# A graph network on one core: order of the first stage's TensorE work, and where the first layer's bias is added

## The diff under test

The first weight has a semaphore of its own (`s_w_first`), and it alone is turned at the start; the other five are turned after the second batch's products, into another bank. The products that pick and sum the edge counts are written earlier in TensorE's order. The two products per batch that laid the bias into the product's buffer are left out, so `xl` of the first layer has no bias in it; `bl + br` goes into `xr`'s row, and `bl + bias` is added in the third stage as the column of the activation that applies the relu. The column comes by two more loads, and the sums of the biases move to a later place on VectorE.

```diff
--- before.py
+++ after.py
@@ -161,6 +161,7 @@
     t.att_bias = [sb(f"att_bias{i}", [P, 3, P]) for i in range(2)]
     t.att_cols = [sb(f"att_cols{i}", [P, 3]) for i in range(2)]
     t.att_bsum = [sb(f"att_bsum{i}", [P, 1]) for i in range(2)]
+    t.skip_col = sb("skip_col", [P, 2])
     t.hT = sb("hT", [P, WINDOWS, P])
     t.b1_row = sb("b1_row", [P, D])
     t.self_score = [sb(f"self_score{i}", [P, WINDOWS]) for i in range(2)]
@@ -277,11 +278,14 @@
         s_lists = sem("s_lists")
         s_copy = sem("s_copy")
         s_x = [sem(f"s_x{b}") for b in range(NBATCH)]
+        s_w_first = sem("s_w_first")
         s_w = sem("s_w")
+        s_cols = sem("s_cols")
         s_dve = sem("s_dve")
         s_wturn = sem("s_wturn")
         s_wt = sem("s_wt")
-        s_bias = sem("s_bias")
+        s_wturn_first = sem("s_wturn_first")
+        s_wt_first = sem("s_wt_first")
         s_chosen = sem("s_chosen")
         s_picked = sem("s_picked")
         s_below = sem("s_below")
@@ -344,6 +348,9 @@
                 sp.dma_start(t.src_all[0:EDGE0].rearrange("(p j) -> p j", p=P), spread[:, 0:1]).then_inc(s_lists, 16)
                 sp.dma_start(t.dst_all[EDGE0 + EDGES:].rearrange("(p j) -> p j", p=P), far[:, :]).then_inc(s_lists, 16)
                 sp.dma_start(t.src_all[EDGE0 + EDGES:].rearrange("(p j) -> p j", p=P), spread[:, :]).then_inc(s_lists, 16)
+                Wl, bl, Wr, br, Wres, bias, att = layers[0]
+                for k, v in enumerate((bl, bias)):
+                    sp.dma_start(t.skip_col[:, k:k + 1], v.rearrange("(p o) -> p o", o=1)).then_inc(s_cols, 16)
                 sp.dma_start(t.ew_all[0:EDGES].rearrange("(p j) -> p j", p=P // 4),
                              edge_weight.rearrange("(p j) -> p j", p=P // 4)).then_inc(s_copy, 16)
                 sp.dma_start(t.ea4_all[0:EDGES * 4].rearrange("(p j) -> p j", p=P // 4),
@@ -354,6 +361,7 @@
                     sp.dma_start(a[k * EDGES:].rearrange("(p j) -> p j", p=P), zeros[:, 0:k * TAIL // P]).then_inc(s_copy, 16)
                 sp.dma_start(t.slab_equi[TILES], zeros[:, 0:2 * D]).then_inc(s_copy, 16)
                 sp.wait_ge(s_copy, 16 * 7)
+                sp.wait_ge(s_cols, 32)
 
             @block.vector
             def _(dve):
@@ -386,12 +394,6 @@
                 step(last_below)
                 step(dve.tensor_tensor(below[:, 0:1], below[:, 0:1], below[:, 1:2], ALU.add))
                 dve.tensor_scalar(spread_below[:, :], t.ident[0:CUTS, 0:CUTS], below[:, 0:1], None, ALU.mult).then_inc(s_below, 1)
-
-                dve.wait_ge(s_w, 16 * 18)
-                for i in range(2):
-                    step(dve.tensor_tensor(t.att_bias[i][:, 0, :], t.att_bias[i][:, 0, :], t.att_bias[i][:, 2, :], ALU.add))
-                    dve.tensor_tensor(t.att_bias[i][:, 1, :], t.att_bias[i][:, 1, :], t.att_bias[i][:, 2, :], ALU.subtract)
-                    dve.tensor_tensor(t.att_bsum[i][:, :], t.att_cols[i][:, 0:1], t.att_cols[i][:, 1:2], ALU.add).then_inc(s_bias, 1)
 
                 dve.wait_ge(s_total, 1)
                 dve.memset(first[:, 0:1], 0.0)
@@ -450,6 +452,14 @@
                 dve.tensor_copy(t.window_row[:, :], wrow[0:1, :])
                 step(dve.tensor_tensor(t.same[:, 1:], wrow[:, 1:], wrow[:, 0:TABLE - 1], ALU.is_equal))
                 step(dve.tensor_scalar(t.newwin[:, :], t.same[:, :], -1.0, BIG, ALU.add, ALU.mult))
+                dve.wait_ge(s_w, 16 * 17)
+                step(dve.tensor_tensor(t.att_bias[1][:, 0, :], t.att_bias[1][:, 0, :], t.att_bias[1][:, 2, :], ALU.add))
+                dve.tensor_tensor(t.att_bias[1][:, 1, :], t.att_bias[1][:, 1, :], t.att_bias[1][:, 2, :], ALU.subtract)
+                dve.tensor_tensor(t.att_bias[0][:, 1, :], t.att_bias[0][:, 0, :], t.att_bias[0][:, 1, :], ALU.add)
+                dve.wait_ge(s_cols, 32)
+                step(dve.tensor_tensor(t.skip_col[:, 0:1], t.skip_col[:, 0:1], t.skip_col[:, 1:2], ALU.add))
+                for i in range(2):
+                    dve.tensor_tensor(t.att_bsum[i][:, :], t.att_cols[i][:, 0:1], t.att_cols[i][:, 1:2], ALU.add)
                 for b in range(BLOCKS):
                     dve.wait_ge(s_table_turn, b + 1)
                     dve.tensor_copy(t.src[:, b * P:(b + 1) * P], weights[:, b % 2, 0:P]).then_inc(s_src_taken, 1)
@@ -462,7 +472,7 @@
             def _(act):
                 for i, (Wl, bl, Wr, br, Wres, bias, att) in enumerate(layers):
                     for k, m in enumerate((Wl, Wr, Wres)):
-                        act.dma_start(W[:, i, k, :], m).then_inc(s_w, 16)
+                        act.dma_start(W[:, i, k, :], m).then_inc(s_w if i + k else s_w_first, 16)
                     for k, v in enumerate((bl, br, bias)):
                         act.dma_start(t.att_bias[i][:, k, :], row(v)).then_inc(s_w, 16)
                     for k, v in enumerate((bl, br, att)):
@@ -484,16 +494,18 @@
                     act.activation(t.dstrel[:, b * P:(b + 1) * P], bank[:, b % 2, P:2 * P], ACT.Copy)
                     act.activation(t.lastrel[:, b * P:(b + 1) * P], bank[:, b % 2, 2 * P:3 * P], ACT.Copy).then_inc(s_table_taken, 1)
 
-                act.wait_ge(s_wturn, 1)
-                for i in range(2):
-                    last_copy = act.activation(t.att_wt[i][:, :, :].rearrange("k m n -> k (m n)"), weights[:, i, 0:3 * P], ACT.Copy)
-                last_copy.then_inc(s_wt, 1)
+                act.wait_ge(s_wturn_first, 1)
+                act.activation(t.att_wt[0][:, 0, :], weights[:, 0, 0:P], ACT.Copy).then_inc(s_wt_first, 1)
                 copies(0)
                 copies(1)
-                taken(0)
-                for b in range(2, NBATCH):
-                    copies(b)
-                    taken(b - 1)
+                for b in range(NBATCH - 1):
+                    taken(b)
+                    if b + 2 < NBATCH:
+                        copies(b + 2)
+                    if b == 1:
+                        act.wait_ge(s_wturn, 1)
+                        act.activation(t.att_wt[0][:, 1:3, :].rearrange("k m n -> k (m n)"), bank[:, 0, 0:2 * P], ACT.Copy)
+                        act.activation(t.att_wt[1][:, :, :].rearrange("k m n -> k (m n)"), bank[:, 1, 0:3 * P], ACT.Copy).then_inc(s_wt, 1)
                     if b == 3:
                         act.wait_ge(s_window_row, 1)
                         act.activation(wrow[:, 0:512], weights[:, 0, :], ACT.Copy)
@@ -520,12 +532,9 @@
                 def products(b):
                     pe.wait_ge(s_ht, b + 1)
                     wait(pe, s_xl, b)
-                    for c, n in ((0, 4), (1, 3)):
-                        pe.matmul(prod[:, c, 0:n * P], t.ones[0:1, :], bcast_mid(t.att_bias[0][0:1, 0, :], n),
-                                  start=True, stop=False, skip_group_check=True)
                     for w in range(BATCH):
                         last_prod = pe.matmul(prod[:, w // 4, (w % 4) * P:(w % 4 + 1) * P], t.hT[:, b * BATCH + w, :], t.att_wt[0][:, 0, :],
-                                              start=False, stop=True, skip_group_check=True)
+                                              start=True, stop=True)
                     last_prod.then_inc(s_prod, 1)
 
                 def tables(b):
@@ -538,35 +547,40 @@
                         last_turn = pe.transpose(bank[:, b % 2, k * P:(k + 1) * P], table[:, b, k, :], t.ident[:, :])
                     last_turn.then_inc(s_table_turn, 1)
 
-                pe.wait_ge(s_w, 16 * 18)
+                pe.wait_ge(s_w_first, 16)
                 pe.wait_ge(s_dve, 2)
-                for i in range(2):
-                    for k in range(3):
-                        last_turn = pe.transpose(weights[:, i, k * P:(k + 1) * P], W[:, i, k, :], t.ident[:, :])
-                last_turn.then_inc(s_wturn, 1)
+                pe.transpose(weights[:, 0, 0:P], W[:, 0, 0, :], t.ident[:, :]).then_inc(s_wturn_first, 1)
                 turn(0)
                 pe.wait_ge(s_chosen, 1)
                 for h in range(2):
                     last_pick = pe.matmul(bank[0:CUTS, h, 0:HALF], chosen[:, :], dst_b[:, h * HALF:(h + 1) * HALF], start=True, stop=True)
                 last_pick.then_inc(s_picked, 1)
-                pe.wait_ge(s_wt, 1)
-                pe.wait_ge(s_bias, 1)
+                turn(1)
+                pe.wait_ge(s_wt_first, 1)
                 products(0)
-                turn(1)
                 pe.wait_ge(s_below, 1)
                 pe.matmul(weights[:, 0, 0:CUTS], t.ones[0:COUNT_P, :], whole[:, :], start=True, stop=False)
                 pe.matmul(weights[:, 0, 0:CUTS], t.ones[0:CUTS, :], spread_below[:, :], start=False, stop=True).then_inc(s_total, 1)
+                turn(2)
                 products(1)
-                turn(2)
+                pe.wait_ge(s_w, 16 * 17)
+                for i, k in ((0, 1), (0, 2), (1, 0), (1, 1), (1, 2)):
+                    place = k if i else k - 1
```

(22 more changed lines are left out.)

## What the kernel has to compute

```python
def gatv2_layer(x, Wl, bl, Wr, br, att, Wres, bias, src, dst):
    xl = x @ Wl.T + bl
    xr = x @ Wr.T + br
    m = jax.nn.leaky_relu(xl[src] + xr[dst], NEG_SLOPE)
    e = m @ att
    emax = jax.ops.segment_max(e, dst, num_segments=N)
    ex = jnp.exp(e - emax[dst])
    denom = jax.ops.segment_sum(ex, dst, num_segments=N)
    alpha = ex / denom[dst]
    out = jax.ops.segment_sum(alpha[:, None] * xl[src], dst, num_segments=N)
    return out + x @ Wres.T + bias
...
h = gatv2_layer(emb, l1_Wl, l1_bl, l1_Wr, l1_br, l1_att, l1_Wres, l1_bias, src, dst)
h = jax.nn.relu(h)
out = gatv2_layer(h, l2_Wl, l2_bl, l2_Wr, l2_br, l2_att, l2_Wres, l2_bias, src, dst)
```

## The kernel as it stood

| | before |
|---|---|
| median of 3 runs | 6029.96 us (6029.05 to 6032.52) |
| the profiled execution's own time | 6028.41 us |
| its span in the profile | 6026.5 us |
| TensorE busy | 4532.5 us (75%) |
| VectorE busy | 4085.1 us (68%) |
| GpSimd busy | 4192.8 us (70%) |
| ScalarE busy | 2611.3 us (43%) |

### Its profile

The page is one execution under the profiler, slowest core; times in us unless marked ns, Lnnn a source line. Parts: engine busy times, 40 slices in busy tenths (PEclk is TensorE's granted clock), DMA queues, the critical chain, the costliest instruction groups (busy, mean ns, idle before and its releaser), DMA issues. The chain is left out here.

```text
span 6026.5 us, 136154 instructions
## 1 busy us (share of the span) xinstructions
PE 4532.5 (75%) x27746; PEld 3669.4 (61%) x27746; DVE 4085.1 (68%) x15331; ACT 2611.3 (43%) x7056; POOL 4192.8 (70%) x4752
## 2 busy tenths in 40 slices
PE   7888888768888887699999878988888734444443
PEld 5777777657777776477777765666666533333332
DVE  3777777657777776499898975877777644444444
ACT  1666666526666665322222226877788610000003
POOL 3677777637777775577777755777777567777774
PEclk7999999979999999899999988999999955555556
DMA  5777777757777776599888863555555534444442
GB/s 153 183 185 184 184 184 184 171 170 190 184 184 184 185 184 169 153 224 217 211 211 210 212 154 97 161 156 155 155 159 156 152 92 106 105 106 107 106 106 69
DMA packets 1330263, 972.70 MB, mean 161 GB/s; under 512 B 178237, under 2 KB 1258557, under 8 KB 1329962
## 3 DMA queue, kind: packets, MB, share of 16 engines
q1 hardware_dynamic: 751834, 445.80, 27.1%
q0 software_dynamic: 139056, 288.54, 21.9%
q10 hardware_dynamic: 439216, 236.72, 16.0%
HBM read 601.41 MB, written 375.05 MB: 162 GB/s over the span
## 5 line engine op out<-in xcount | busy, mean ns | idle before, releaser
L584 POOL DMA_INDIRECT as_rows<-xl,src x1664 | 1579.9, 949 | 619.2 <-issue 505.3
L584 POOL DMA_INDIRECT es_rows<-sv,src x832 | 816.5, 981 | 253.5 <-issue 252.9
L584 POOL DMA_INDIRECT ms_rows<-ha,src x832 | 795.6, 956 | 273.6 <-issue 251.2
L584 POOL DMA_INDIRECT ns_rows<-xd,src x832 | 789.9, 949 | 262.9 <-issue 253.2
L1049 PE MATMUL as_banks<-ident,as_rows 128*128 128x128 f32 x3328 | 677.5, 285 | 308.7 <-DMA as_rows<-xl,src 301.9
L2336 PE MATMUL ns_total<-ns_rows,ns_pick 128*128 128x129 f32 x1664 | 430.1, 439 | 637.4 <-DMA ns_rows<-xd,src 572.0
L2336 PEld LDWEIGHTS ns_total<-ns_rows,ns_pick 128*128 128x128 f32 x1664 | 372.6, 329 | 694.9 <-DVE ns_pick L2348 457.5
L1049 PEld LDWEIGHTS as_banks<-ident,as_rows 128*128 128x128 f32 x3328 | 507.2, 192 | 375.6 <-issue 363.8
L1050 PE MATMUL as_banks<-as_hot_t,as_xr 128*128 128x128 f32 x3328 | 647.7, 277 | 0.0
L2348 DVE TENSOR_SCALAR ns_pick<-iota_f,dstrel 128x128 f32<-128x128 f32 x832 | 263.4, 318 | 562.7 <-PE ns_total L2336 562.7
L1110 DVE SCALAR_TENSOR_TENSOR as_leaky<-as_banks,as_leaky 128x512 f32<-128x512 f32 x416 | 287.7, 692 | 478.4 <-ACT as_leaky L988 430.2
(11 more groups left out here) (385 smaller groups left out, 10578.0 us busy)
## 6 DMA issues: line engine op xcount, KB each, us to landing
slab_att<-as_acc ACTq DMA_DIRECT2D x416, 260.0 KB
as_xr<-xr SPq DMA_DIRECT2D x1664, 64.0 KB
slab_equi<-es_acc SPq DMA_DIRECT2D x208, 512.0 KB
slab_max<-ms_acc ACTq DMA_DIRECT2D x208, 258.0 KB
slab_norm<-ns_acc SPq DMA_DIRECT2D x208, 258.0 KB
as_dst_row<-dst_rows SPq DMA_DIRECT2D x416, 128.0 KB
ms_hb<-hb SPq DMA_DIRECT2D x832, 64.0 KB
as_rows<-xl,src POOLq DMA_INDIRECT x1664
```

What stands on the lines that cost most here:

```text
L584: pool.indirect_dma_start(out=rows[:, q, j, 0:width], out_offset=None, in_=table, in_offset=bass.IndirectOffsetOnAxis(ap=t.src[:, n:n + 1] ...
```

## Expected

The prediction took the first stage to be bound by TensorE's order of work. Bias products (20.8 us) plus an earlier start (7.5 us) made 28.3 us, ending the stage near 68 us and giving 6002 us, range 5992 to 6015.

## Measured

About level: a run takes 0.22% less time than it did.

The changed kernel takes 6019.75 us (median of 11 runs, 6006.55 to 6026.74) against 6029.96 us before (also 11 runs, 6017.83 to 6040.73). The ratio is 0.9978, 95% interval 0.9968 to 0.9987: some 13 us less (8 to 19), outside the forecast's 15 to 38. The profiled execution took 6015.9 us, its span is 6014.0 us.

A forecast was written before the change was run, and what follows sets the result against it.

The forecast's parts named there:

- the 28.3 of the forecast: First stage: the sum of 20.8 us from the removed bias products and 7.5 us from the earlier start.
- the 68 us that was forecast: First stage: its predicted end, near 68 us, where the next stage had started at 96.58 us.
- The bias products, 20.8 us of TensorE's chain, come back whole.: First stage, TensorE: removing the bias products that begin every batch should return all their 11.7 + 9.1 = 20.8 us.
- The first batch starts some 7.5 us sooner.: First stage's start: one weight no longer waits for other loads; ScalarE's readiness at 18.7 us limits the gain to some 7.5 us.
- The counts come 12 us sooner, so gathers and tables stay off the path or nearly so.: First stage: the count chain, whose sum reached VectorE at 38.77 us, comes some 12 us sooner, keeping gathers and tables off the path.
- The copies as a floor near 57 us.: First stage: big copies of edge data, done near 57 us, make a gain over 37 us unlikely.
- More slices at a lower clock of TensorE.: Later stages' sweeps: one more 151 us slice at 7 tenths, not 9, costs up to 30 us; time 6032 us.
- The relu's column adds no instruction in the third stage.: Third stage: applying the bias as the relu's column was claimed to add no instruction.

## Review

### Why the prediction was too large

The main cause: the changed first stage is no longer ended by TensorE's batches but by the other chain, that of edge lists, gathers and index tables, and that chain did not get shorter: VectorE was through with the tables and the window row at 67.55 us, before the change at 67.15. Its gathers wait for the lists until 40 us and then share the DMA engines with 5 MB of bulk copies. The stage's end came 17.4 us sooner (96.58 to 79.14 us), not the 28.3 of the forecast, and 4.3 us of that are lost again in the opening of the second stage. With the bulk copies moved out of the stage it ended at 70.11 us, 26.5 us sooner, close to the 68 us that was forecast, and the whole kernel took 0.9968 of the time before (0.9956 to 0.9980), against 0.9978 (0.9968 to 0.9987) for the change alone; as the intervals overlap, the gain of those 9.0 us is shown for the stage and not for the whole time.

Not all of the 9.0 us are shown to be the copies'. The lists landed 4.2 us sooner in that run (36.19 us for 40.35), and in four kernels that leave the copies in place they landed anywhere between 37.8 and 40.4 us. The cleaner run holds the copies back until the gathers have landed: the lists came 1.0 us sooner and VectorE's work behind the tables 6.0 us sooner, so some 5 us are the copies' alone. What makes the lists land so late stays open.

- *The bias products, 20.8 us of TensorE's chain, come back whole.* On TensorE they came back with more: from the first batch to the sixth batch's end it needed 49.3 us before (29.73 to 79.02) and 19.5 us after (21.43 to 40.97), as the products also ran faster (mean 408 ns, then 311) and waited less for ScalarE. But what TensorE saved beyond the tables' chain it then stood idle for: 15.1 and 11.1 us. With the bias products alone left out (and the bias added nowhere) the stage ended 15.2 us sooner, not 20.8, as TensorE then stood 13.9 us behind one store that ScalarE took 13.7 us to issue. The whole kernel took 0.9979 of the time before, as with the full change (0.9978): beside this part, the new order adds nothing that the time shows.
- *The first batch starts some 7.5 us sooner.* It started 8.3 us sooner (29.73, then 21.43 us). The new order alone, with two products of zeros per batch kept in, brought 8.4 us at the stage's end. The two parts make 23.6 us when each is done alone, and 17.4 together: alone, each leaves TensorE's batches as the end of the stage; together they do not.
- *The counts come 12 us sooner, so gathers and tables stay off the path or nearly so.* This step failed. The counts came 14.2 us sooner, but the gathers started only 4.3 us sooner: GpSimd now waited for the edge lists, whose last small writes are issued at 25 to 28 us, behind 18 us of issuing loads of x, and which were complete at about 40 us. The gathers then ran beside more of the copies, and the sources' rows took a median 10.2 us to land, before 3.3 us. From the first gather to the use of its rows it took 10.8 us, before 7.4: the first table began 0.9 us sooner than before. The lists and the copies are different links. With the lists' writes put first, the stage ended only 3.0 us sooner than with the change alone; with the copies gone the landing took a median 3.6 us, and the stage ended 9.0 us sooner.
- *The copies as a floor near 57 us.* They ended near 54 us (the last was issued by 34.9 us, and the queue's engine waited 18.8 us more). What was missed is what they do before they end: they delayed the gathers, and ScalarE took 18.02 us to issue one store of `xl`, where it takes 0.4 us with the copies out of the stage.
- *More slices at a lower clock of TensorE.* The granted clock over the span is 0.873, before 0.875, and its line by slices is the same. That way to no gain did not occur over the sweeps. A small piece of it did: in the second stage's opening the clock was 0.61 where it had been 0.70, and that opening took 4.3 us longer.
- *The relu's column adds no instruction in the third stage.* True of the count, but each got longer: 687 ns for 598 over 512 elements, 573 for 485 over 384; for 14 of them, 1.2 us of ScalarE.

Two pieces of the change's own order lie on the chain that now ends the stage. The sums of the biases, which VectorE had done beside TensorE's work, stand between the window row and the first cast of the sources (1.1 us, 68.21 to 69.28 us). And the seventh batch's products stand in TensorE's order behind the third table, where they take 3.0 us (70.49 to 73.47 us), though the rows they multiply were ready, and the product's buffer was free, at 59.0 us. No run moved either.

The Trainium skill, page "DMA: Bandwidth & Descriptors", section "Issuing engines are not separate DMA queues", says that transfers started by different engines end up on the same 16 DMA engines and interleave there. The traces agree: the gathers come from GpSimd's queue and the copies from another, and the median of 10.2 us to landing became 3.6 when the copies left.

In the two profiled executions 4.3 us of the 17.4 are gone at the start of the first sweep, as the second stage's opening, from its first product to the sweep's first comparison on VectorE, took 53.7 us instead of 49.4. The sweep starts 13.2 us sooner (132.81 us for 145.99), near the 13 us of the medians; that the later stages add nothing is not shown by this, as single runs of one kernel lie some 20 us apart.

### What to carry to other kernels

Before a chain's saving is added up, follow the other chain of the same stage to its end, with the transfers that it waits for: two savings that are worth 8 and 15 us when each is made alone were worth 17 together, as a second chain lay close behind. A start that moves ahead in time moves into other traffic; what a transfer took before (3.3 us) holds only for the moment at which it ran. Bulk transfers that nobody needs in a stage are worth moving out of it: here its end came 9.0 us sooner with them gone.

### What the runs showed of the hardware that was not expected

An engine's issue of a DMA can itself last long: ScalarE's issue of one 448 KB store took 18.02 us while the bulk copies ran, and ScalarE's work behind it stood still. Beside the copies such an issue took 11.8 to 18.0 us in five kernels, and 8.5 us in the one that held the copies back; with the copies out of the stage every store took 0.4 us. The copies are not the whole condition: before the change two stores were issued while they ran, at 39.75 and 48.96 us, and took 0.39 and 0.37 us. In the five kernels it was the third store or a later one that lasted, issued 3.2 to 5.2 us behind the one before; before the change the two lay 9.2 us apart. What else it takes stays open.

A ScalarE activation with a column as its bias, reading the same accumulators, took 89 ns more than one without (687 and 598 ns). The change also flattened the addressing of the tile; plain copies of that size took 0.60 us with either addressing, so the column is the likelier reason, but no run changes one without the other.

TensorE's clock in the second stage's opening is not explained. Stretches of the opening behind its first seven batches of products, in the kernel before, the changed one, the one with TensorE's waits filled, and the one with the bias products alone left out. After the stretch and its length stand the busy us and instructions of TensorE, its weight loads, VectorE, ScalarE and GpSimd; the last figures are the granted clock (mean of the stretch), the DMA share and GB/s:

```profile
109.50:146.00 36.50, 32.27 (x128) 23.74 (x126) 10.13 (x21) 8.12 (x14) 22.84 (x22) 0.70 0.45 124
```
```profile
92.80:132.80 40.00, 36.54 (x128) 26.43 (x126) 10.20 (x20) 8.10 (x14) 21.38 (x22) 0.61 0.43 115
```
```profile
89.71:130.00 40.29, 36.81 (x128) 26.63 (x126) 10.22 (x21) 8.10 (x14) 21.71 (x22) 0.61 0.42 113
```
```profile
93.90:131.10 37.20, 32.83 (x128) 23.62 (x126) 10.10 (x20) 8.12 (x14) 23.21 (x23) 0.70 0.46 124
```

The same TensorE instructions take 3.5 us more at a mean granted clock of 0.61 than at 0.70 of full speed, both between the levels of 1.2 and 2.4 GHz. Standing idle in the first stage does not explain it: with 75 products put into the idle stretches the clock is 0.61 again, and with the bias products alone left out it is 0.70, though TensorE had stood idle for 13.9 us there too. What sets it there stays open.
